# The second stage of a graph layer: order of ScalarE's late work, place of the packed last rows, and the final additions

## The edit

- The late count of 16 tiles in two chunks (10, 6) becomes three (9, 2, 5). The chunk of 9 and the four conversions to `g_hi` move ahead of ScalarE's jump; behind it stands a one-element Copy.
- TensorE does the high part of block 0, then the packed last rows, then the low part of block 0, the high part of block 1, the small product that joins the packed statistics, and then the rest of blocks 1 and 2; the flag's product is last.
- VectorE treats the packed rows between the blocks' statistics. The additions of blocks 0 to 2 stand together behind the statistics of block 2; `rstd` is multiplied in there, and ScalarE's h is only relu(x - mean).
- The epsilon enters the variance by a constant sixth of the statistics, so GpSimd's `var_eps` goes; in stage one mean and scale are multiplied by `rstd` in one operation, and behind the products no multiplication is left on GpSimd.
- SyncE stores the packed rows first.

```diff
 COUNTS = {9: (0, 2), 10: (2, 2), 11: (4, 2), 13: (6, 2), 14: (8, 2)}
-LATE_COUNTS = [(10, 10), (20, 6)]
+LATE_COUNTS = [(10, 9), (19, 2), (21, 5)]
 CHUNKS = [*COUNTS.values(), *LATE_COUNTS]
...
         def sync_stores(sp):
-            for b, (first, rows) in enumerate(BLOCKS[:-1]):
-                sp.wait_ge(rows_made[b], 1)
-                sp.dma_start(dram["out"][first:first + rows, :], rows_out[0:rows, b, :]).then_inc(stored[b], 16)
             first, rows = BLOCKS[-1]
             sp.wait_ge(rows_made[LAST], 1)
             sp.dma_start(dram["out"][first:first + rows, :].rearrange("r (q j) -> q r j", q=PARTS), rows_last[:]
                          ).then_inc(stored[LAST], 16)
-
-        def scales(pool, at, n, batch, square):
-            of = slice(at, at + n)
-            pool.wait_ge(var_done, batch + 1)
-            nc.gpsimd.tensor_scalar(var_eps[:, of], mv[:, of, 1], EPS, square, ALU.add, ALU.mult).then_inc(eps_added, 1)
-            nc.gpsimd.tensor_scalar(minus_mean[:, of], mv[:, of, 0], -1.0, 1.0, ALU.mult, ALU.mult
+            for b, (first, rows) in enumerate(BLOCKS[:-1]):
+                sp.wait_ge(rows_made[b], 1)
+                sp.dma_start(dram["out"][first:first + rows, :], rows_out[0:rows, b, :]).then_inc(stored[b], 16)
+
+        def scales(pool, s):
+            t, n = STEPS[s]
+            of = slice(t, t + n)
+            pool.wait_ge(var_done, s + 1)
+            nc.gpsimd.tensor_scalar(turn[:, of, 1], mv[:, of, 0], -H_SCALE, 1.0, ALU.mult, ALU.mult
                                     ).then_inc(mean_turned, 1)
-            pool.wait_ge(eps_added, batch + 1)
-            nc.gpsimd.tensor_tensor(rstd[:, of], var_eps[:, of], minus_half[:, 0:n], ALU.pow).then_inc(rstd_done, 1)
-            pool.wait_ge(mean_turned, batch + 1)
-            pool.wait_ge(rstd_done, batch + 1)
-            nc.gpsimd.tensor_tensor(nmr[:, of], minus_mean[:, of], rstd[:, of], ALU.mult).then_inc(stat_done, 1)
+            nc.gpsimd.tensor_tensor(rstd[:, of], mv[:, of, 1], minus_half[:, 0:n], ALU.pow).then_inc(rstd_done, 1)
+            pool.wait_ge(mean_turned, s + 1)
+            pool.wait_ge(rstd_done, s + 1)
+            nc.gpsimd.tensor_tensor(line[:, of, :], turn[:, of, :],
+                                    rstd[:, of].rearrange("p (n a) -> p n a", a=1).broadcast_to([P, n, 2]), ALU.mult
+                                    ).then_inc(stat_done, 1)
+
+        def row_scales(pool, b):
+            pool.wait_ge(var_done, len(STEPS) + PLACE[b] + 1)
+            if b < LAST:
+                nc.gpsimd.tensor_scalar(minus_mean[:, b:b + 1], mv[:, T + b, 0:1], -1.0, 1.0, ALU.mult, ALU.mult
+                                        ).then_inc(mean_turned, 1)
+            nc.gpsimd.tensor_tensor(rstd_own[:, b:b + 1], mv[:, T + b, 1:2], minus_half[:, 0:1], ALU.pow
+                                    ).then_inc(rstd_done, 1)
...
-            for s, (t, n) in enumerate(STEPS):
-                scales(pool, t, n, s, H_SCALE ** -2)
+            pool.wait_ge(scale_laid, 1)
+            for s in range(len(STEPS)):
+                scales(pool, s)
...
         def pool_rows(pool):
-            for b in range(LAST):
-                scales(pool, T + b, 1, len(STEPS) + b, 1.0)
-            at = T + LAST
-            pool.wait_ge(var_done, len(STEPS) + len(BLOCKS))
-            nc.gpsimd.tensor_scalar(var_eps[:, at:at + 1], mv[:, at:at + 1, 1], EPS, 1.0, ALU.add, ALU.mult
-                                    ).then_inc(eps_added, 1)
-            pool.wait_ge(eps_added, len(STEPS) + len(BLOCKS))
-            nc.gpsimd.tensor_tensor(rstd[:, at:at + 1], var_eps[:, at:at + 1], minus_half[:, 0:1], ALU.pow
-                                    ).then_inc(rstd_done, 1)
+            for b in ROW_ORDER:
+                row_scales(pool, b)
...
-                nc.scalar.activation(h32[t % H_RING], x[:, t, :], ACT.Relu, bias=nmr[:, t:t + 1],
-                                     scale=rstd[:, t:t + 1]).then_inc(h_made, 1)
+                nc.scalar.activation(h32[t % H_RING], x[:, t, :], ACT.Relu, bias=line[:, t, 1:2],
+                                     scale=line[:, t, 0:1]).then_inc(h_made, 1)
...
-
-        def act_rows(act):
+            count_ones(act, LATE_COUNTS[0])
             for c in range(C):
                 act.wait_ge(g_done, c + 1)
                 nc.scalar.activation(g_hi[:, c, :], g_acc[c], ACT.Copy,
                                      scale=G_SCALE / (ADJ_SCALE * H_SCALE)).then_inc(g_hi_made, 1)
+
+        def act_rows(act):
+            act.wait_ge(act_counted, len(CHUNKS) - 2)
+            nc.scalar.activation(sign[:, 0, 0:1], ones[:], ACT.Copy).then_inc(act_warm, 1)
+            act.wait_ge(act_warm, 1)
             for b in range(LAST):
-                if b < len(LATE_COUNTS):
-                    count_ones(act, LATE_COUNTS[b])
-                act.wait_ge(stat_done, len(STEPS) + b + 1)
-                nc.scalar.activation(h2_acc[b], x1[:, b, :], ACT.Relu, bias=nmr[:, T + b:T + b + 1],
-                                     scale=rstd[:, T + b:T + b + 1]).then_inc(h2_made, 1)
+                if b + 1 < LAST:
+                    count_ones(act, LATE_COUNTS[b + 1])
+                act.wait_ge(mean_turned, len(STEPS) + b + 1)
+                nc.scalar.activation(h2_acc[b], x1[:, b, :], ACT.Relu, bias=minus_mean[:, b:b + 1]).then_inc(h2_made, 1)
...
-                    ins = nc.vector.bn_aggr(mv[:, k, :], bn6[:, k, 0, :])
+                    ins = nc.vector.bn_aggr(mv[:, k, :], bn6[:, k].rearrange("p a n -> p (a n)"))
...
+            nc.vector.memset(bn6[:, :, 1, :], 0.0).then_inc(eps_zeroed, 1)
+            nc.vector.memset(spread_parts[:, PARTS, :], 0.0).then_inc(eps_zeroed, 1)
             nc.vector.memset(own_part[:], 0.0).then_inc(part_zeroed, 1)
+            dve.wait_ge(eps_zeroed, 2)
+            nc.vector.memset(bn6[:, :, 1, 2], EPS * D)
+            nc.vector.memset(spread_parts[:, PARTS, 2:3], EPS * D / PARTS).then_inc(eps_laid, 1)
             dve.wait_ge(part_zeroed, 1)
             for q in range(PARTS):
...
+            def row_variances(b):
+                dve.wait_ge(product_done, b + 1)
+                add_product(b)
+                linked(nc.vector.bn_stats(bn6[:, T + b, 0, :], x1[:, b, :]))
+                nc.vector.bn_aggr(mv[:, T + b, :], bn6[:, T + b].rearrange("p a n -> p (a n)")).then_inc(var_done, 1)
+
             def add_rows(b):
                 dve.wait_ge(h2_made, b + 1)
-                nc.vector.tensor_tensor(rows_out[:, b, :], h2_acc[b], x1[:, b, :], ALU.add).then_inc(rows_made[b], 1)
+                dve.wait_ge(rstd_done, len(STEPS) + PLACE[b] + 1)
+                nc.vector.scalar_tensor_tensor(out=rows_out[:, b, :], in0=h2_acc[b], scalar=rstd_own[:, b:b + 1],
+                                               in1=x1[:, b, :], op0=ALU.mult, op1=ALU.add).then_inc(rows_made[b], 1)
...
-            for b in range(LAST):
-                dve.wait_ge(product_done, b + 1)
-                add_product(b)
-                linked(nc.vector.bn_stats(bn6[:, T + b, 0, :], x1[:, b, :]))
-                nc.vector.bn_aggr(mv[:, T + b, :], bn6[:, T + b, 0, :]).then_inc(var_done, 1)
-                if b == 1:
-                    add_rows(0)
-
-            dve.wait_ge(act_counted, len(CHUNKS))
-            nc.vector.tensor_reduce(ones_of_row[:], ones_seen[:], AX.X, ALU.add).then_inc(ones_summed, 1)
-            dve.wait_ge(product_done, LAST + 1)
+            dve.wait_ge(last_done, 1)
             linked(nc.vector.scalar_tensor_tensor(out=x1_last[:], in0=last_product, scalar=1.0 / (G_SCALE * W_SCALE),
                                                   in1=x1_last[:], op0=ALU.mult, op1=ALU.add))
             linked(nc.vector.bn_stats(spread_last[:], x1_last[:]))
             dve.wait_ge(own_part_made, 1)
-            nc.vector.tensor_tensor(spread_parts[:], spread_last[:].rearrange("p (a n) -> p a n", a=1).broadcast_to(
-                [P, PARTS, 6]), own_part[:], ALU.mult).then_inc(parts_spread, 1)
-            add_rows(1)
+            nc.vector.tensor_tensor(spread_parts[:, 0:PARTS, :],
+                                    spread_last[:].rearrange("p (a n) -> p a n", a=1).broadcast_to([P, PARTS, 6]),
+                                    own_part[:], ALU.mult).then_inc(parts_spread, 1)
+            row_variances(0)
             dve.wait_ge(parts_joined, 1)
             nc.vector.bn_aggr(mv[:, T + LAST, :], spread_acc).then_inc(var_done, 1)
-            add_rows(2)
-            s = T + LAST
-            dve.wait_ge(rstd_done, len(STEPS) + len(BLOCKS))
-            linked(nc.vector.tensor_scalar(h2_last[:], x1_last[:], mv[:, s, 0:1], rstd[:, s:s + 1], ALU.subtract,
-                                           ALU.mult))
-            nc.vector.scalar_tensor_tensor(out=rows_last[:], in0=h2_last[:], scalar=0.0, in1=x1_last[:],
-                                           op0=ALU.max, op1=ALU.add).then_inc(rows_made[LAST], 1)
+            dve.wait_ge(var_done, len(STEPS) + PLACE[LAST] + 1)
```

(75 more changed lines are left out.)

## The computation

```python
def reference(x, adj, weight, bias, pairs, Wq, bq, Wk, bk):      # x 3327 x 512, adj 3327 x 3327
    h = relu(layernorm(x))
    x = x + adj @ (h @ weight) + bias
    h = relu(layernorm(x))
    # attention between the listed pairs; a pair counts only where its element of adj is exactly 1,
    # and a node always counts for itself, so without such elements this factor is the identity
    return x + factor @ h
```

## Where the time went without the edit

| | |
|---|---|
| time, median of 3 runs | 85.47 us (85.3 to 85.84) |
| profiled execution, its time | 85.68 us |
| its span on the slowest core | 84.6 us (all cores 83.3 to 84.6) |
| PE, DVE, ACT, POOL busy | 71.3, 59.6, 60.1, 47.4 us |
| chain that ended last, by engine | PE 68%, DMA 8%, issue 5%, DVE 5%, ACT 4%, POOL 3% |
| the same, by line, GpSimd's scales | L283 1%, L276 1% |
| L276 GpSimd var_eps, x20 | 9.3 us, mean 466 ns |
| out<-rows_out, x3 of 256 KB | 2.8 us from issue to landing |

### Profiler output for the unedited kernel

The page is one execution under the profiler, slowest core; times in us unless marked ns, Lnnn a source line. Parts: engine busy times, 40 slices in busy tenths (PEclk is TensorE's granted clock), DMA queues, the critical chain, the costliest instruction groups (busy, mean ns, idle before and its releaser), DMA issues.

```text
span 84.6 us, 1670 instructions; the slowest of 8 cores (83.3 to 84.6 us)
## 1 busy us (share of the span) xinstructions
PE 71.3 (84%) x416; PEld 36.9 (44%) x416; DVE 59.6 (71%) x119; ACT 60.1 (71%) x83; POOL 47.4 (56%) x111
## 2 busy tenths in 40 slices
PE   1999659859999999999999999999999599992200
PEld 0333225425555555555555555555555244450100
DVE  3064989959999999888888998867500096588640
ACT  0623296399999899999999999999200999397300
POOL 3643563878462644777978878788991000543320
PEclk9999999999999999999999999999999999999755
DMA  0988999999999999999999700000000000003043
GB/s 0 230 132 234 266 305 340 326 324 294 361 324 331 325 347 322 349 305 297 313 305 331 188 15 0 0 4 8 8 8 4 0 8 0 0 0 124 12 168 123
DMA packets 6440, 14.86 MB, mean 176 GB/s; under 512 B 788, under 2 KB 2580, under 8 KB 6292
## 3 DMA queue, kind: packets, MB, share of 16 engines
q1 hardware_dynamic: 6132, 14.41, 55.5%
q10 hardware_dynamic: 288, 0.24, 0.8%
HBM read 13.80 MB, written 0.85 MB: 173 GB/s over the span
## 4 chain that ended last, share of the span: by engine, by line
PE 68%; DMA 8%; issue 5%; DVE 5%; ACT 4%; POOL 3%; SPq 2%; DVEq 0%; POOLq 0%; ACTq 0%
PE psum L526 19%; PE psum L530 19%; PE psum L527 19%; DMA adjT<-adjT_own 8%; PE psum L561 3%; PE psum L566 3%; PE psum L562 3%; ACT psum L346 2%; ACT h_hi L358 1%; SPq L239 1%; DVE bn L496 1%; DVE x_own L480 1%; DVE bn L402 1%; POOL nmr L283 1%; POOL var_eps L276 1%
## 5 line engine op out<-in xcount | busy, mean ns | idle before, releaser
L526 PE MATMUL psum<-a_hi,h_hi 128*128 128x416 f16 x104 | 35.2, 339 | 2.2 <-ACT h_hi L358 2.1
L527 PE MATMUL psum<-a_lo,h_hi 128*128 128x416 f16 x104 | 35.2, 339 | 0.0
L276 POOL TENSOR_SCALAR var_eps<-mv 128x1 f32<-128x1 f32 (+1 forms) x20 | 9.3, 466 | 24.6 <-DVE mv L408 13.1
L530 PE MATMUL psum<-a_hi,h_lo 128*128 128x416 f16 x104 | 21.1, 339 | 0.7 <-DVE h_lo L427 0.7
L346 ACT ACTIVATE psum<-x,nmr,rstd 128x512 f32<-128x512 f32 x25 | 18.7, 771 | 2.3 <-POOL nmr L283 2.3
L402 DVE BATCH_NORM_STATS2 bn<-x 128x6 f32<-128x512 f32 x26 | 17.9, 687 | 3.4 <-DMA x<-x_own 3.3
L435 DVE TENSOR_TENSOR h_lo<-psum,h_hi 128x1024 f16<-128x1024 f32 (+1 forms) x16 | 15.8, 988 | 5.3 <-ACT h_hi L358 5.3
L526 PEld LDWEIGHTS psum<-a_hi,h_hi 128*128 128x128 f16 x104 | 10.2, 98 | 11.5 <-issue 3.7
L367 ACT ACTIVATE a_hi<-adjT 128x832 f16<-128x832 f32 (+1 forms) x17 | 12.3, 725 | 3.5 <-DMA adjT<-adjT_own 3.5
L358 ACT ACTIVATE h_hi<-psum 128x1024 f16<-128x1024 f32 (+1 forms) x16 | 13.4, 837 | 1.5
L530 PEld LDWEIGHTS psum<-a_hi,h_lo 128*128 128x128 f16 x104 | 10.1, 98 | 9.1 <-issue 1.1
(11 more groups left out here) (55 smaller groups left out, 53.3 us busy)
## 6 DMA issues: line engine op xcount, KB each, us to landing
x<-x_own SPq DMA_DIRECT2D x9, 512.0 KB, 15.4
adjT<-adjT_own SPq DMA_DIRECT2D x9, 416.0 KB, 17.7
x<-x_own SPq DMA_DIRECT2D x7, 256.0 KB, 8.0
adjT<-adjT_own SPq DMA_DIRECT2D x7, 208.0 KB, 8.3
w_raw<-w SPq DMA_DIRECT2D x1, 1024.0 KB, 19.1
out<-rows_out SPq DMA_DIRECT2D x3, 256.0 KB, 2.8
bias<-b SPq DMA_DIRECT2D x1, 256.0 KB, 16.2
x<-x_own ACTq DMA_DIRECT2D x1, 128.0 KB, 2.8
```

Source lines behind the costliest of these rows:

```text
L276: nc.gpsimd.tensor_scalar(var_eps[:, of], mv[:, of, 1], EPS, square, ALU.add, ALU.mult).then_inc(eps_added, 1)
L526: nc.tensor.matmul(g_acc[c], hi, a_hi[:, t % RING, :], start=(t == 0), stop=False)
L527: nc.tensor.matmul(g_acc[c], hi, a_lo[:, t % RING, :], start=False, stop=False)
L530: return nc.tensor.matmul(g_acc[c], h_lo[:, t % RING, c * P:(c + 1) * P], a_hi[:, t % RING, :], start=False, stop=(t == T - 1))
```

## Timing with the edit

Run time went down by 2.6%.

The changed kernel took 83.74 us (median of 4 runs, 82.9 to 84.43) against 85.65 us: ratio 0.9742, 95% interval 0.9685 to 0.9799. By the ratios the gain is 2.2 to 2.9 us; the second measurement is the tighter one, and the two intervals overlap. In the profiled execution the cores span 81.0 to 81.5 us, but for core 0, which took 83.4 us; so all rows but those of the page are of core 7, as the rows of before are.

A forecast was written before the change was run, and what follows sets the result against it. The end was taken as set by a chain: TensorE's stage-one products, ScalarE's g_hi, stage-two products, VectorE's tail, last store. Savings of 1.5 + 0.2 = 1.7 us, rounded down to 1.6, gave 83.9 us, 83.1 to 85.0 for 8 in 10.

The forecast's parts named there:

- The hand-over frees TensorE for 1.0 us: Between the stages: 9 tiles (3.4 us) fit ScalarE's 5.92 us idle time; TensorE starts stage two about 1.0 us earlier.
- TensorE gives the gain back: Stage two: packed rows (0.86 us) and joining product (0.48 us) ahead of block 2 put its sum near 75.9 to 76.1.
- The shorter tail is the gain: After block 2's sum: without the packed chain behind it, the last store is issued near 80.2 us instead of 82.01.
- Stage one's scales give 0.2 us: First tiles: GpSimd's shorter scales, on the chain of waits, give an estimated 0.2 us, partly hidden by loads.
- Three stores started close together queue: At the end: three 256 KB stores start 0.7 us apart and queue; 3.0 us allowed, span ends near 83.1 us.

The follow-up runs named there:

- the second measurement: The changed kernel without an edit, measured again beside the follow-up experiments: 83.06 us against 85.87 us for the kernel before, ratio 0.9664 (0.9628 to 0.9699).

## Review

### Why the time was predicted right, and one term wrong

The main cause of the gain of 2.2 to 2.9 us is not one but three parts of similar size, which add up. Put into the old kernel alone, ScalarE's hand-over (9 tiles counted and g_hi made ahead of the jump) gave 84.63 us against 85.78, and 1.15 us on the median core; stage one's shorter scales gave 84.65 us and 0.90 us; stage two's new order and arithmetic gave 84.96 us and 0.76 us. Together that is 2.81 us, and the whole change measured 2.77 us (81.42 against 84.19). The predicted 83.9 us lay near the first measurement, 83.74, and 0.8 us above the second, 83.06; the range of 83.1 to 85.0 held the first and just missed the second. That the first came so close is in part luck, as one term of the sum was 0.7 us too small.

- **The hand-over frees TensorE for 1.0 us, because the count fits into idle time and the table load moves behind the jump: right.** ScalarE's count of 9 tiles took 3.41 us against an estimated 3.4; TensorE's wait of 0.98 us went to zero; the load of 1.28 us now starts at 68.22 us, and nothing waits for it. It is there in both kernels, at the first activation behind the jump. That fits the Trainium skill, "ScalarE activation tables: per-element evaluation and per-set limits", section "Table sets in the compiler and the runtime": the back end places table loads block by block. By the same page of the Trainium skill (section "What a function is on this engine") a load is 1283 ns, and the traces show 1.28 us.
- **TensorE gives the gain back, as packed rows and joining product now stand ahead of block 2: right, a little too dear.** Priced at 0.86 and 0.48 us, they cost 0.79 (67.10 to 67.89) and 0.14 us (70.49 to 70.63), with 0.09 us more ahead of the packed rows; the way to block 2's sum grew by 1.03 us, from 8.04 to 9.07. The joining product alone had shown its latency at the idle end of the old kernel; in a full stream it is only its share of the issue.
- **The shorter tail is the gain: right in size, but it is the smallest of the three parts.** From block 2's sum to the end the forecast meant 7.1 us (83.1 less 76.0), and it took 7.15 instead of 8.85. With TensorE's 1.03 us against it, stage two alone measured 0.76 us. Within it the packed rows' place is an estimated 0.4 to 0.5 us: with them put back behind block 2 the median core took 82.12 us against 81.42, but 0.33 us of that are a wait of TensorE for all four parts of `g_lo` that the old kernel does not have. What is left for multiplying by rstd in the additions and dropping GpSimd's multiplications is about 0.3 us; no run took it alone. With the new place a pause of VectorE in the tail, 0.56 us in the old kernel, is gone too; its cause stays open.
- **Stage one's scales give 0.2 us: this is the step that failed.** The mechanism, a shorter chain of waits through GpSimd, was right; the size was not: alone they gave 0.90 us (1.2% of the time, interval 0.7 to 1.8%). The term was set low because loads were thought to hide it. But the chain of waits of the old kernel ran from 13.8 to 16.2 us through GpSimd alone (var_eps 0.61, minus_mean 0.19, rstd 0.56, nmr 0.62 us and the gaps), TensorE stood idle for 0.8 to 1.3 us behind it, and from there on it did not wait again in stage one, so what is saved at that tile moves everything behind it. The chain shrank from 2.40 us (2.0 on half of the cores) to 1.54, TensorE's wait to 0.41 (0.55 at most on any core), and stage one ended 0.79 us earlier on the median core.
- **Three stores started close together queue, 3.0 us from the last issue to the end: right in the sum, not in its pieces.** The last addition ended at 78.30 us and the span at 81.5, 3.2 us later. But 0.8 us of that lie ahead of the last issue: SyncE's issue of the second store took 1.32 us instead of 0.38, so the last was issued at 79.1, and 2.4 us remained. From issue to landing 256 KB took 2.8 to 3.3 us by core, against 2.4 to 3.0 before. With block 0's addition put ahead of block 2's sum, the last two stores no longer touch and the median core is 0.69 us faster, though the times (83.07 and 83.06 us) do not tell the two apart. Doing the three additions together is thus no part of the gain, and by the spans it costs 0.7 us.

The forecast's 1.7 us, rounded down to 1.6, were 1.0 for the hand-over, 0.5 for stage two (its 1.5 less the 1.0) and 0.2 for stage one. Measured alone the three gave 1.15, 0.76 and 0.90 us: 0.7 of the 1.1 us that were missing are stage one's. Stage two's share of them, 0.26 us, is about what the packed rows and the joining product were priced too high: 1.34 us for 1.03.

### What to carry to other kernels

When the bound engine runs without a gap from some tile on, what shortens the last wait before that stretch moves all that follows, however small its share of the chain (GpSimd had 3% of it here, and stage one's scales gave 0.90 us): look for it in the chain of waits at the start, not only at the end. A table load or first activation behind a jump belongs where the engine is idle; do the urgent work ahead of the jump. When work is moved from the tail into a saturated engine's stream, price it at its rate there, and give equal stores room between them rather than finishing them together (0.7 us of the median core here, not told apart by time).

### What the runs showed of the hardware that was not expected

- GpSimd's `var_eps` and `nmr` of one element per partition take 0.19 us, but 0.60 us (13.82) and 0.61 us (15.61) when they start within 0.04 us of VectorE's `a_lo` (0.59 and 0.56 us), which reads two tensors in SBUF; they end within 0.05 us of its end. That agrees with the Trainium skill, "SBUF — State Buffer", section "SBUF: two separate sides": the two engines share a pair of ports under an exclusive lock, which a VectorE instruction with two SBUF inputs takes against a GpSimd one that reads SBUF. The recorded starts are too close to say which came first, and no run here separated the lock from chance of timing.
- The store of the packed rows, 64 KB, moves at 79 to 87 GB/s (the changed kernel, between 75.6 and 76.2 us), as against 350 to 410 GB/s for the 256 KB stores. By an estimate from these rates it takes 64 / 85 = about 0.75 us and the large one 256 / 380 = about 0.7: a quarter of the bytes takes as long.
- A 256 KB store's issue on SyncE takes 0.38 us, but 0.95 to 1.42 us when another one was issued about 0.6 us before, and the next issue stands behind it. With more room between the stores the longest is 0.77 us.
